# Counting edges into the adjacency matrix: two edge tiles in one PSUM bank, copied out together

## The chip, the cores and the metric

One core of a Trainium2 chip runs the whole program. The metric is the device time of one execution in microseconds, the median over the runs; lower is better.

## The reference, cut to what matters

A graph of 3125 nodes (64 features each) and 53125 edges, sorted by target node (`dst`). Six dense graph layers use the plain or weighted sum over a node's incoming edges, then five layers use edge features as well:

```python
src = concatenate([_s, _d, _loop]); dst = concatenate([_d, _s, _loop])
order = argsort(dst); src, dst = src[order], dst[order]

msg = h[src]
agg = segment_sum(msg, dst, num_segments=n)
deg = segment_sum(ones, dst, num_segments=n)
x   = x + (h @ W_self + (agg / max(deg, 1)) @ W_neigh + b)
...
msg = h[src] * e * dot_scale[l]
agg = segment_sum(msg, dst, num_segments=n)
```

## The kernel before, in words

**The matrix of counts.** The first six layers do not gather rows. The kernel first builds `adj`, which holds for each pair of nodes the number of edges between them: 128 partitions (the low seven bits of the source) by 25 source blocks by ACOLS target columns, bf16. Each neighbour sum is then a run of dense matmuls of `adj` against the features (L1190). The stage between the set-up and these matmuls is the counting stage.

**Set-up.** VectorE works out, in a long chain of instructions that each wait for the last (`link`), each edge's low and high source bits, the first and last target node of each tile of 128 edges (`first_node`, `last_node`), and four flags in `spread` (L1619 to L1637) that say whether every tile covers fewer than 12 nodes. All engines branch on the flag: if it is clear they run the narrow program, else a program that gathers rows. Then VectorE writes the per-tile tables `key`, `first_i` (L1580) and `carry_i` (L1639 to L1645), the slots of the edges for the later layers (L1649 to L1674), clears five blocks of `adj` (L1772) while ScalarE clears the other late ones (L1062), and begins to count.

**Counting.** 416 tiles in 26 rounds of 16 (`rounds`, L503: the first round is peeled, the rest are a loop on each engine). Three engines form a pipeline:

- VectorE (`hot`, L1775 to L1783) writes for eight tiles at a time the one-hots of the low source bits (`hot_low`, L1778, 128 x 1024, a ring of 16 tiles), and for each tile the one-hot of its key (`hot_key`, L1782, 128 x 300, a ring of BATCH = 8). A key is 12 x (source block) + (target - the tile's first target). A write waits until the tile eight before, and the one after that, which may read it as carry, is counted (`counted`).
- TensorE (`count_edges`, L1155) multiplies the two for a tile into one of four PSUM banks (L1168, 300 columns). A second matmul of 25 columns, 12 apart (L1171), adds the last tile's counts for the node that both tiles share (the carry). Its place in the ring of keys comes from a register; 16 of these are loaded at the start of a round (`TENSOR_LOAD`, L1158). It waits for the low one-hots, the key and, for the bank, for the copy four tiles before (`added`).
- ScalarE (`copy_counts`, L1080) copies the bank's 25 x 12 counts into `adj` at the tile's first node (L1087), a place from a register, 16 loaded at the start of a round (L1079). Each copy also waits for the copy before it.

**Beside it.** POOL scatters the edges' features to their slots, 416 indirect DMAs (L738) that begin when the slots are known. SyncE loads their sources and waits for them. After 16 of its 26 chunks POOL waits for VectorE's `diagonal_ready`, late in the third dense stage, takes the self loops off `adj` (L734), and goes on.

**After it.** VectorE waits for the last copy (`added`) and for the inputs (`loaded`), then starts the dense stages at L1831.

## Time and profile before

| | |
|---|---|
| median of three runs | 2440.89 us (2440.03 to 2442.32) |
| the profiled execution | 2435.64 us |
| its span, first to last instruction | 2433.5 us |
| TensorE, VectorE, ScalarE, POOL busy | 83%, 76%, 50%, 65% of the span |
| TensorE's granted clock, mean | 0.89 of full speed |

The span is that of the instructions in the trace; the execution's own time has a little around it. Shares of busy time are means over very different stages: the edge layers take the last 1500 us, the counting stage lies between 81 and 361 us.

### The profile page before, as it was taken

The page shows a single profiled execution, that of the slowest core. Times are in us where ns is not written, and L with a number is a line of the kernel's source. Part 1 is how long each engine was busy: PE and PEld are TensorE (multiplying, and loading weights), DVE is VectorE, ACT ScalarE, POOL GpSimd, SP SyncE. Part 2 cuts the span into 40 slices and gives each one's busy share as a digit, 9 for nine tenths or more (in the row PEclk, how much of TensorE's full clock was granted, in tenths as well). Part 3 has the DMA queues.
Part 4 walks back from the last instruction along what each step waited for, and adds up shares of the span by engine and source line. Part 5 has one row for each costly group of instructions (what it writes and reads, how often), then busy time and mean ns, then how long its engine had stood idle before and what let it go on. Part 6 is the DMA issues. An engine that isn't in the chain of part 4 may idle for free.

```text
span 2433.5 us, 63409 instructions
## 1 busy us (share of the span) xinstructions
PE 2024.0 (83%) x23587; PEld 1652.1 (68%) x23588; DVE 1848.6 (76%) x3048; ACT 1206.2 (50%) x2200; POOL 1589.1 (65%) x1444
## 2 busy tenths in 40 slices
PE   2466657778677938888887999999999999999996
PEld 0233327768677926677676888888888888888885
DVE  8766658677434167987887988889788988889786
ACT  3566661110111026777775555555555555555554
POOL 1677777100777404777765777777777777777776
PEclk7555558889788969999998999999999999999998
DMA  6111111000111013333333333333333333333332
GB/s 239 22 22 25 21 27 27 9 1 0 22 27 27 8 43 98 107 123 108 107 112 109 118 128 122 118 118 119 128 117 122 116 121 128 119 110 121 126 124 62
DMA packets 229871, 207.11 MB, mean 85 GB/s; under 512 B 135939, under 2 KB 144387, under 8 KB 228587
## 3 DMA queue, kind: packets, MB, share of 16 engines
q1 hardware_dynamic: 216299, 196.33, 26.8%
q0 software_dynamic: 13312, 7.27, 1.4%
q8 instruction: 169, 2.77, 0.5%
q14 instruction: 91, 0.75, 0.1%
HBM read 151.39 MB, written 52.13 MB: 84 GB/s over the span
## 4 chain that ended last, share of the span: by engine, by line
POOL 31%; PE 31%; ACT 15%; DVE 12%; issue 8%; ACTq 2%; DMA 1%; POOLq 1%; DVEq 0%; SPq 0%
POOL adj L767 14%; POOL adj L772 14%; PE agg_ps L1190 12%; ACT adj L1087 7%; ACT adj L951 6%; PE e_ps L1397 5%; PE agg_ps L1418 4%; PE agg_ps L1438 3%; PE z_ps L1386 3%; POOL adj L780 2%; DVE outs L1860 1%; ACTq L1079 1%; PE e_ps L1206 1%; ACT parts L1118 1%; POOL X L788 1%
## 5 line engine op out<-in xcount | busy, mean ns | idle before, releaser
L772 POOL TENSOR_TENSOR adj<-adj 128x512 bf16<-128x512 f32 x410 | 503.5, 1228 | 320.9 <-ACT adj L951 320.9
L738 POOL DMA_INDIRECT slots<-staged,slot_at x416 | 451.2, 1085 | 190.5 <-issue 130.5
L767 POOL TENSOR_TENSOR adj<-adj 128x512 f32<-128x512 f32 x410 | 531.3, 1296 | 10.2 <-ACT adj L946 9.9
L951 ACT ACTIVATE adj<-adj 128x512 bf16<-128x512 f32 x410 | 258.4, 630 | 513.5 <-POOL adj L767 511.3
L1397 PE MATMUL e_ps<-adj 128*128 128x128 f32 x3280 | 446.8, 279 | 7.8 <-DVE adj L2039 4.9
L1397 PEld LDWEIGHTS e_ps<-adj 128*128 128x128 f32 x3280 | 405.3, 192 | 37.4 <-issue 30.4
L2053 DVE SCALAR_TENSOR_TENSOR adj<-adj 128x512 f32<-128x512 f32 x410 | 393.5, 960 | 4.5 <-ACT adj L940 4.5
L1190 PE MATMUL agg_ps<-parts,adj 128*128 128x194 bf16 (+1 forms) x3750 | 336.9, 252 | 67.0 <-ACT parts L1118 67.0
L1418 PE MATMUL agg_ps<-adj 128*128 128x64 bf16 x9840 | 377.3, 193 | 0.0
L1190 PEld LDWEIGHTS agg_ps<-parts,adj 128*128 128x128 bf16 (+1 forms) x3750 | 329.5, 100 | 70.1 <-ACT parts L1118 67.9
L1438 PEld LDWEIGHTS agg_ps<-adj 128*128 128x128 fp8e4 x3280 | 260.2, 98 | 167.3 <-issue 156.8
L1418 PEld LDWEIGHTS agg_ps<-adj 128*128 128x128 fp8e4 x9840 | 362.9, 98 | 3.9
L1438 PE MATMUL agg_ps<-adj 128*128 128x192 bf16 x3280 | 348.3, 248 | 10.2 <-POOL adj L772 10.2
L2047 DVE TENSOR_TENSOR adj<-agg_ps,adj 128x512 f32<-128x512 f32 x410 | 281.0, 685 | 51.8 <-PE agg_ps L1418 41.4
L1386 PE MATMUL z_ps<-adj 64*128 64x512 f32 x820 | 275.6, 648 | 11.5 <-DMA adj<-turned_attr 10.1
L940 ACT ACTIVATE adj<-z_ps,adj 128x512 f32<-128x512 f32 x410 | 275.6, 672 | 6.2 <-PE z_ps L1386 6.2
L1168 PE MATMUL agg_ps<-X,turned_rows 128*128 128x300 bf16 x416 | 164.1, 413 | 130.4 <-ACT adj L1087 68.9
L2039 DVE TENSOR_TENSOR adj<-e_ps,adj 128x512 f32<-128x512 f32 x328 | 224.7, 685 | 52.8 <-PE e_ps L1397 52.3
L946 ACT ACTIVATE adj<-adj 128x512 bf16<-128x512 f32 x410 | 252.1, 615 | 21.7 <-DVE adj L2047 21.7
L1087 ACT ACTIVATE adj<-agg_ps 128x300 f32 x416 | 184.9, 444 | 97.4 <-PE agg_ps L1171 66.5
L1782 DVE TENSOR_SCALAR X<-iota_key,parts 128x300 bf16<-128x300 f16 x416 | 116.6, 310 | 95.4 <-PE agg_ps L1171 93.5
L1168 PEld LDWEIGHTS agg_ps<-X,turned_rows 128*128 128x128 bf16 x416 | 43.4, 104 | 209.2 <-DVE X L1782 85.5
(279 smaller groups left out, 2133.3 us busy)
## 6 DMA issues: line engine op xcount, KB each, us to landing
adj<-turned_attr SPq DMA_DIRECT2D x164, 256.0 KB, 3.0
adj<-hot_sources SPq DMA_DIRECT2D x164, 256.0 KB, 3.6
adj<-hot_targets_in SPq DMA_DIRECT2D x164, 256.0 KB, 2.6
slots<-cat SPq DMA_DIRECT2D x8, 1394.0 KB, 18.0
adj<-slots SPq DMA_DIRECT2D x41, 272.0 KB, 3.4
turned_attr<-adj SPq DMA_DIRECT2D x41, 256.0 KB, 3.4
hot_sources<-adj SPq DMA_DIRECT2D x41, 256.0 KB, 2.0
hot_targets_in<-adj SPq DMA_DIRECT2D x41, 256.0 KB, 2.5
```

The lines of the kernel that those rows point to most:

```text
L738: nc.gpsimd.indirect_dma_start(out=slots, out_offset=bass.IndirectOffsetOnAxis(ap=slot_at[:, t:t + 1], axis=0), in_=staged[:, k % 2, j, :] ...
L767: nc.gpsimd.tensor_tensor(rest_u[:, u % 2, :, :], msg_u[:, u % 2, :, :], parts_u[:, u % 3, :, 0, :], ALU.subtract).then_inc(rest_done, 1)
L772: nc.gpsimd.tensor_tensor(parts_u[:, u % 3, :, 2, :], rest_u[:, u % 2, :, :], parts_u[:, u % 3, :, 1, :], ALU.subtract).then_inc(low_done, 1)
L951: nc.scalar.activation(parts_u[:, n % 3, :, 1, :], rest_u[:, n % 2, :, :], ACT.Copy)\
L1087: nc.scalar.activation(adj[:, :, bass.ds(first[j], SPAN)], agg_ps[:, at:at + KEYS].rearrange("p (c n) -> p c n", n=SPAN), ACT.Copy)\
L1190: last = nc.tensor.matmul(agg_ps[0:m, at:at + PW], adj[:, c, lo:lo + m], parts[:, c, :], start=c == 0, stop=c == NB - 1)
L1386: nc.tensor.matmul(z_ps[:, n % 2, :], W1Z[rows_of, l, u % 2, :, :], attr_u[rows_of, q % RING, :], start=True, stop=True).then_inc(z_done, 1)
L1397: last = nc.tensor.matmul(edge_ps[:, j * P:(j + 1) * P], act_u[:, n % 2, j * P:(j + 1) * P], WE2[:, l, :, :], start=l > 0, stop=True, skip ...
L1418: last = nc.tensor.matmul(g_ps[:, k, :], hot_src[:, q % RING * 2 + u % 2, k, :], Hp[:, b, r, :], start=r == 0, stop=r == 2)
L1438: last = nc.tensor.matmul(sums_ps[:, at % 2, :], hot_dst[:, q % RING * 2 + u % 2, k, :], parts_u[:, n % 3, k, :, :], start=first, stop=ends)
L2047: V.tensor_tensor(msg_u[:, n % 2, :, :], g_ps[:, :, :], e_u[:, n % 2, :, :], ALU.mult)\
L2053: V.scalar_tensor_tensor(act_u[:, n % 2, :], y_u[:, n % 2, :], 0.1, y_u[:, n % 2, :], ALU.mult, ALU.max).then_inc(act_done, 1)
```

## The change

Tiles are counted in pairs. A bank now holds 25 blocks of 20 columns. TensorE first writes zeros to the last eight columns of each block (200 columns, from `no_carry`), counts the even tile into the first twelve, adds the carry of the pair before, and counts the odd tile into twelve columns that begin at the distance of the two tiles' first nodes, which comes from a register (`second_i`, at most 12). ScalarE copies 25 x 20 columns. `counted` and `added` now count pairs, and each round loads eight places on ScalarE and twice eight on TensorE. The flag also tests that each pair covers fewer than 20 nodes and that its second tile begins at most 12 after its first. ACOLS grows from 3136 to 3144. VectorE's one-hots stay as they were.

```diff
-ACOLS = NODES + SPAN - 1
+PAIR_SPAN = 20
+PAIR_KEYS = NB * PAIR_SPAN
+TILE_PAIRS = TILES // 2
+ACOLS = NODES + PAIR_SPAN - 1
...
-        carry_i = edge_keys[:, 3, :].bitcast(i32)
+        carry_i = edge_keys[:, 3, 0:TILE_PAIRS].bitcast(i32)
+        second_i = edge_keys[:, 3, TILE_PAIRS:TILES].bitcast(i32)
...
-                    ring = SLOTS * QUAD
+                    ring = SLOTS * QUAD // 2
...
-                        nc.scalar.activation(adj[:, :, bass.ds(first[j], SPAN)],
-                                             agg_ps[:, at:at + KEYS].rearrange("p (c n) -> p c n", n=SPAN), ACT.Copy)\
-                          .then_inc(added, 1)
+                        nc.scalar.activation(adj[:, :, bass.ds(first[j], PAIR_SPAN)],
+                                             agg_ps[:, at:at + PAIR_KEYS].rearrange("p (c n) -> p c n", n=PAIR_SPAN),
+                                             ACT.Copy).then_inc(added, 1)
...
+                    pairs = ring // 2
                     _, carry = nc.values_load_multi_w_load_instructions(
-                        carry_i[0:1, bass.ds(i * ring, ring)], engines=[pe.engine], min_val=0, max_val=NO_CARRY,
+                        carry_i[0:1, bass.ds(i * pairs, pairs)], engines=[pe.engine], min_val=0, max_val=NO_CARRY,
...
-                    for j in range(ring):
+                    _, second = nc.values_load_multi_w_load_instructions(
+                        second_i[0:1, bass.ds(i * pairs, pairs)], engines=[pe.engine], min_val=0, max_val=SPAN,
...
+                    for w in range(pairs):
+                        j = 2 * w
+                        at = w % SLOTS * BANK
                         if j % BATCH == 0:
                             pe.wait_ge(low_ready, i * (ring // BATCH) + (j // BATCH + 1))
+                        wait(pe, added, i * pairs + (w - SLOTS + 1))
                         pe.wait_ge(key_ready, i * ring + (j + 1))
-                        wait(pe, added, i * ring + (j - SLOTS + 1))
...
+                        whole = agg_ps[:, at:at + PAIR_KEYS].rearrange("p (c n) -> p c n", n=PAIR_SPAN)
+                        nc.tensor.matmul(whole[:, :, SPAN:PAIR_SPAN], hot_low[:, j, :],
+                                         no_carry[:, 0:PAIR_KEYS - KEYS], start=True, stop=True)
+                        nc.tensor.matmul(whole[:, :, 0:SPAN], hot_low[:, j, :], keys_of(j), start=True, stop=True)
+                        if not (isinstance(i, int) and i == 0 and w == 0):
+                            of = both[:, bass.ds(carry[w], KEYS)].rearrange("p (c n) -> p c n", n=SPAN)[:, :, 0]
+                            nc.tensor.matmul(whole[:, :, 0],
+                                             hot_low[:, (j - 1) % ring, :], of,
+                                             start=False, stop=True, skip_group_check=True)
+                        pe.wait_ge(key_ready, i * ring + (j + 2))
+                        nc.tensor.matmul(by_node(agg_ps[:, bass.ds(second[w] + at, PAIR_KEYS)]), hot_low[:, j + 1, :],
+                                         keys_of(j + 1), start=False, stop=True, skip_group_check=True)\
+                          .then_inc(counted, 1)
...
+            by_pair = [t.rearrange("p (w two) -> p w two", two=2) for t in (first_node, last_node)]
+            link(V.tensor_tensor(digit[:, 0:TILE_PAIRS], by_pair[1][:, :, 1], by_pair[0][:, :, 0], ALU.subtract))
+            link(V.tensor_scalar(window_f[:, 0:TILE_PAIRS], digit[:, 0:TILE_PAIRS], float(PAIR_SPAN), None, ALU.is_ge))
+            link(V.tensor_tensor(digit[:, 0:TILE_PAIRS], by_pair[0][:, :, 1], by_pair[0][:, :, 0], ALU.subtract))
+            link(V.tensor_scalar(window_f[:, TILE_PAIRS:TILES], digit[:, 0:TILE_PAIRS], float(SPAN), None, ALU.is_gt))
+            link(V.tensor_reduce(spread[:, 5:6], window_f[:, :], AX.X, ALU.max))
...
+            link(V.tensor_tensor(spread[:, 3:4], spread[:, 3:4], spread[:, 5:6], ALU.max))
...
-            link(V.tensor_scalar(carry_i[:, 1:TILES], cmp[:, 0:TILES - 1], float(NO_CARRY), None, ALU.add))
+            cmp_by_pair = cmp.rearrange("p (w two) -> p w two", two=2)
+            link(V.tensor_scalar(carry_i[:, 1:TILE_PAIRS], cmp_by_pair[:, 0:TILE_PAIRS - 1, 1], float(NO_CARRY), None,
+                                 ALU.add))
             link(V.memset(carry_i[:, 0:1], NO_CARRY))
+            link(V.tensor_tensor(second_i, by_pair[0][:, :, 1], by_pair[0][:, :, 0], ALU.subtract))
+            link(V.tensor_copy(first_i[:, 0:TILE_PAIRS], by_pair[0][:, :, 0]))
...
-                                wait(v, counted, i * ring + (j - BATCH + 1))
+                                wait(v, counted, i * (ring // 2) + ((j - BATCH) // 2 + 1))
...
-                            wait(v, counted, i * ring + (j - BATCH + 2))
+                            wait(v, counted, i * (ring // 2) + ((j + 1 - BATCH) // 2 + 1))
...
-                    v.wait_ge(added, TILES)
+                    v.wait_ge(added, TILE_PAIRS)
```

## Rows read from the trace of the kernel before

**Rows 1.** The page's chain of work that ended last, by line.

```profile
POOL adj L767 14%; POOL adj L772 14%; PE agg_ps L1190 12%; ACT adj L1087 7%; ACT adj L951 6%; PE e_ps L1397 5%; PE agg_ps L1418 4%; PE agg_ps L1438 3%; PE z_ps L1386 3%; POOL adj L780 2%; DVE outs L1860 1%; ACTq L1079 1%; PE e_ps L1206 1%; ACT parts L1118 1%; POOL X L788 1%
```

**Rows 2.** ScalarE copies by line: ns min/median/max, first and last start in us.

```profile
L1087 ACT ACTIVATE adj<-agg_ps x416: 421/424/511, 81.6 to 360.6; 128x300 f32 x139
...
L1105 ACT ACTIVATE turned_rows<-z_ps x42: 258/597/599, 397.0 to 855.1; 128x512 f32<-128x512 f32 x36, 128x128 f32<-128x128 f32 x6
```

**Rows 3.** Windows: stretch, us, busy us of each engine, granted clock, DMA.

```profile
80.00:120.00 40.00, 25.76 (x121) 12.60 (x121) 27.10 (x76) 25.59 (x58) 31.46 (x29) 0.50 0.15 23
...
320.00:360.00 40.00, 25.45 (x118) 12.20 (x118) 21.32 (x60) 26.94 (x61) 31.16 (x30) 0.50 0.20 27
```

**Rows 4.** Timeline of ScalarE, inside a round and over its end.

```profile
206.19 0.42 ACT L1087 ACTIVATE adj<-agg_ps 128x300 f32 x1 [0.17 <-PE agg_ps L1171]
206.78 0.42 ACT L1087 ACTIVATE adj<-agg_ps 128x300 f32 x1 [0.17 <-PE agg_ps L1171]
...
209.23 0.51 ACT L1087 ACTIVATE adj<-agg_ps 128x300 f32 x1 [0.17 <-ACT adj L1087]
210.82 0.42 ACT L1087 ACTIVATE adj<-agg_ps 128x300 f32 x1 [1.08 <-PE agg_ps L1171]
```

**Rows 5.** Timeline of VectorE at the end of the stage.

```profile
361.14 0.10 DVE L1831 MEMSET parts<- 128x50 bf16 x1 [6.14 <-ACT adj L1087]
```

**Rows 6.** Timeline of TensorE over the end of the same round.

```profile
207.45 0.10 PEld L1171 LDWEIGHTS agg_ps<-X,turned_rows 128*128 128x128 bf16 x1
...
209.41 0.10 PEld L1168 LDWEIGHTS agg_ps<-X,turned_rows 128*128 128x128 bf16 x1 [1.85 <-ACT adj L1087]
209.42 0.43 PE L1168 MATMUL agg_ps<-X,turned_rows 128*128 128x300 bf16 x1 [1.62 <-ACT adj L1087]
...
209.64 0.25 PE L1171 MATMUL agg_ps<-X,turned_rows 128*128 x1
...
209.74 0.43 PE L1168 MATMUL agg_ps<-X,turned_rows 128*128 128x300 bf16 x1
...
210.08 0.43 PE L1168 MATMUL agg_ps<-X,turned_rows 128*128 128x300 bf16 x1
```

**Rows 7.** VectorE's one-hots in the timeline, and the low ones by line.

```profile
80.62 1.75 DVE L1782 TENSOR_SCALAR X<-iota_key,parts 128x300 bf16<-128x300 f16 x8
...
83.42 2.22 DVE L1782 TENSOR_SCALAR X<-iota_key,parts 128x300 bf16<-128x300 f16 x8
...
205.56 0.95 DVE L1782 TENSOR_SCALAR X<-iota_key,parts 128x300 bf16<-128x300 f16 x4
...
L1778 DVE TENSOR_TENSOR turned_rows<-iota_low,parts x52: 1154/1223/1281, 79.5 to 350.7; 128x1024 bf16<-128x1024 f16 x52
```

**Rows 8.** Register loads on the sequencers of ScalarE (16, 1) and TensorE (16, 1).

```profile
L1079 ACTq TENSOR_LOAD <-parts x26: 1016/1023/1118, 79.7 to 349.9; - x26
...
L514 ACTq TENSOR_LOAD <-spread_i x1: 482/482/482, 52.9 to 52.9; - x1
...
L1158 PEldq TENSOR_LOAD <-parts x26: 1102/1108/1307, 56.6 to 348.4; - x26
...
L514 PEldq TENSOR_LOAD <-spread_i x1: 489/489/489, 52.9 to 52.9; - x1
```

**Rows 9.** Timeline of VectorE in the set-up.

```profile
35.59 0.60 DVE L1619 TENSOR_TENSOR adj<-adj 128x416 f32<-128x416 f32 x1 [0.57 <-DVE adj L1616]
36.22 0.38 DVE L1620 TENSOR_SCALAR adj<-adj 128x416 f32<-128x416 f32 x1
36.63 0.59 DVE L1621 TENSOR_REDUCE adj<-adj 128x1 f32<-128x416 f32 x1
```

**Rows 10.** Waits of POOL: for whom, us in total, times, longest.

```profile
POOL adj L734 <- DVEq L1848: 167.4, 1, 167.4
```

**Rows 11.** Windows of TensorE at the first dense matmuls: busy us, granted clock, DMA.

```profile
377.00:378.00 1.00, 0.05 (x1) 0.50 1.21 118
...
381.00:382.00 1.00, 1.00 (x15) 1.00 0.00 0
```

More of the change, by code:

```diff
@@ L209, in gnn_program @@
         window_f = carve([P, TILES])
-        spread = carve([P, 5])
+        spread = carve([P, 6])
         digit = carve([P, TILES])
@@ L1157, in count_edges @@
                     ring = SLOTS * QUAD
+                    pairs = ring // 2
                     _, carry = nc.values_load_multi_w_load_instructions(
-                        carry_i[0:1, bass.ds(i * ring, ring)], engines=[pe.engine], min_val=0, max_val=NO_CARRY,
+                        carry_i[0:1, bass.ds(i * pairs, pairs)], engines=[pe.engine], min_val=0, max_val=NO_CARRY,
                         bass_reorder=False, skip_runtime_bounds_check_because="it is a place in a ring of keys")
-                    for j in range(ring):
+                    _, second = nc.values_load_multi_w_load_instructions(
+                        second_i[0:1, bass.ds(i * pairs, pairs)], engines=[pe.engine], min_val=0, max_val=SPAN,
+                        bass_reorder=False,
+                        skip_runtime_bounds_check_because="the narrow program's second tiles begin within a tile's span")
@@ L1162, in count_edges, with by_node, keys_of @@
+                    def by_node(ap):
+                        return ap.rearrange("p (c n) -> p c n", n=PAIR_SPAN)[:, :, 0:SPAN]
+                    def keys_of(j):
+                        return hot_key[:, j % BATCH, :].rearrange("p (c n) -> p c n", n=SPAN)
+                    for w in range(pairs):
+                        j = 2 * w
+                        at = w % SLOTS * BANK
                         if j % BATCH == 0:
                             pe.wait_ge(low_ready, i * (ring // BATCH) + (j // BATCH + 1))
+                        wait(pe, added, i * pairs + (w - SLOTS + 1))
@@ L1164, in count_edges @@
                         pe.wait_ge(key_ready, i * ring + (j + 1))
-                        wait(pe, added, i * ring + (j - SLOTS + 1))
-                        to = agg_ps[:, j % SLOTS * BANK:j % SLOTS * BANK + KEYS]
-                        starts = isinstance(i, int) and i * ring + j == 0
-                        last = nc.tensor.matmul(to, hot_low[:, j, :], hot_key[:, j % BATCH, :], start=True, stop=True)
-                        if not starts:
-                            of = both[:, bass.ds(carry[j], KEYS)].rearrange("p (c n) -> p c n", n=SPAN)[:, :, 0]
-                            last = nc.tensor.matmul(to.rearrange("p (c n) -> p c n", n=SPAN)[:, :, 0],
-                                                    hot_low[:, (j - 1) % ring, :], of,
-                                                    start=False, stop=True, skip_group_check=True)
@@ L1174, in count_edges @@
-                        last.then_inc(counted, 1)
+                        whole = agg_ps[:, at:at + PAIR_KEYS].rearrange("p (c n) -> p c n", n=PAIR_SPAN)
[7 more added lines that the diff above has]
+                                             start=False, stop=True, skip_group_check=True)
```

## The prediction

> **What bounds the kernel now.** I read the page's chain of waits first. The line that the change is about, ScalarE's copy L1087, holds 7% of the span [rows 1], so the whole question lies in the counting stage, from the first copy at 81.6 us to the last at 360.6 us [rows 2]. The table of windows over that stage has no engine saturated: in 40 us ScalarE is busy 26 to 27 us, VectorE 21 to 27, TensorE 25, at half clock throughout [rows 3]. The bound has to be read from the order of events. ScalarE's copies start 0.59 us apart (206.19, 206.78), of which 0.42 is the copy and 0.17 waiting for its own last copy's semaphore, the register work and the start; at the end of a round of 16 the next copy starts 1.59 us after the last (209.23, 210.82) [rows 4]. 15 x 0.59 + 1.59 = 10.44 us. The real round is (360.6 - 81.6) / 26 = 10.73; call it 10.75, the last copy included, or 279.5 us in 26 rounds. The 3% above the sum are the copies of 0.50 us, as that of 209.23. So **ScalarE sets the pace**: its copy, its handshake and its turn. The dense stages start when it is done: VectorE stood idle 6.14 us for the last copy [rows 5].
>
> The other two sides of the ring have room. TensorE, when nothing holds it, starts a tile every 0.32 to 0.34 us (209.42, 209.74, 210.08), and lets 1.86 us pass between the end of a round's last weight load (207.55) and the next round's first (209.41) [rows 6]: 15 x 0.33 + 0.2 + 1.86 = 7.0 us. VectorE needs two low one-hots of 1.22 us and sixteen keys, which in a row take 0.22 (1.75 / 8), 0.24 (0.95 / 4) or 0.28 (2.22 / 8) us each [rows 7]; with 0.26, 2.44 + 4.16 + about 0.25 for its turn (my estimate: a few register steps of the length seen in ScalarE's handshake) = 6.85 us.
>
> **The change, part by part.**
>
> ScalarE. 208 copies of 500 columns for 416 of 300. The price comes from copies out of PSUM: 421 ns for 300 columns, 597 for 512 [rows 2]; 176 / 212 = 0.83 ns a column, so 500 columns take 0.59 us, and with the 0.17 a pair takes 0.76 (two tiles took 1.18). The load of the places is 1.02 us for 16 registers and 0.48 for one [rows 8], so 0.04 a register and about 0.75 for eight; the turn falls from 1.59 to 1.32. A round: 7 x 0.76 + 1.32 = 6.65, with the same 3%, 6.85 us.
>
> TensorE. A pair is four matmuls: 200 zero columns, 300, 25, 300, or 825 columns; at half clock (1.2 GHz) 0.69 us. From the row: two tiles 0.66, less one carry (0.10 from its start to the next start, 209.64 to 209.74 [rows 6]), plus 200 / 1.2 = 0.17: 0.73. I take 0.77, for two waits and a second register offset. Eight pairs: 6.2 us. The new wait for the second key, in the middle of a pair, holds back only that pair's last matmul. The turn gets a second register load: by 1.11 for 16 and 0.49 for one [rows 8] each load of eight is 0.78, so 0.45 more, and 0.1 for its address: 1.86 + 0.55 = 2.4 us. Bounds: 1.9 (the second load overlaps the first) and 3.05 (it costs a full 1.1).
>
> VectorE does the same work; only its waits are counted in pairs.
>
> Each side alone would thus need 6.85 (ScalarE), 6.85 (VectorE), 6.2 plus what shows of 2.4 (TensorE). What ties them is the ring of eight keys. **The loop that I expect to end last:** TensorE's sequencer is through its turn; the array does pair 0 in 0.77 and its end is seen 0.2 later; only then may VectorE write key 7 (0.26, and 0.05 to start) and the low one-hots of tiles 8 to 15 (1.22), and then keys 8 to 15 (8 x 0.26 = 2.1); the last key lets TensorE's sequencer issue pair 7 (0.1) and go into its turn (2.4). Sum: 0.97 + 0.31 + 1.22 + 2.1 + 0.1 + 2.4 = 7.1 us; with 3% for what the loops do to each other, 7.35. The array itself ends pair 7 at about 6.2 in this loop, so most of the 2.4 us turn lies beside array work: the sequencer runs ahead of the array where semaphores allow.
>
> The stage: 26 x 7.35 = 191.1 for 279.5, **-88.4 us**.
>
> Set-up. VectorE gets six instructions before the flag and loses, after it, half the width of one and gets two of 208 columns. Rows of 416 columns: 0.60 for a two-operand one, 0.38 for a scalar one, 0.59 for a reduction [rows 9]; at 208 I take 0.38 and 0.27, at one column 0.15, each with 0.03 to start. Before the flag: 2 x 0.41 + 2 x 0.30 + 0.62 + 0.18 = 2.2; after it: 0.41 + 0.30 - 0.1 = 0.6. VectorE's instructions stand back to back there, on the way to the first key, so **+2.8 us** is on the path. Wider rows of adj (3144 for 3136 columns) make zeroing and row sums 0.25% longer: 0.3 us at most.
>
> After the stage. All dense work moves up by the same 86 us, if nothing else holds it. The candidate is POOL: its first 256 scatters, then the diagonals, which wait for VectorE; it waited 167.4 us there [rows 10]. 86 us earlier it still waits 80, so it hides the 2.8 us by which its scatters start later too. After the diagonals everything moves with VectorE.
>
> **Sum.** -88.4 + 2.8 + 0.3 = -85.3 us. The profiled execution took 2435.64 us (span 2433.5); 2350.3. The median of the runs is 5.2 us above it: **2355 us**.
>
> A rule speaks against the change. In the row, the carry, whose 25 output columns lie 12 apart, takes 0.10 us from its start to the next start, and the next weight load of 0.10 explains that by itself [rows 6]; so a strided write costs between nothing extra and 4 ns a column. The Trainium skill's page "PSUM — Partial Sum Buffer", section "Specifications (TRN2)", says that any access pattern that isn't contiguous slows matmuls significantly. By it the sum would be that of the first rival, since all 825 columns of a pair are now written so, for 50 of two tiles before. I take nothing extra in the sum, because here the runs are 8 and 12 columns long and the gap has another cause.
>
> **The rivals.**
>
> 1. *Writes in runs are slow, and the kernel gets slower.* Before, the 300 columns are one run; after, they are 25 runs of 12 with gaps. If each column of these cost 4 ns, a pair would take 3.3 us, a round 26.4 and the stage 686 us: 2851. It decides from about 1.35 us a pair (8 x 1.35 = 10.8 us, the round of before), or 1.6 ns a column; a price of 2 ns gives a pair of 1.65, a round of 13.2 and 2508 us, which I take for this case. For it: no row has such a write. Against it: the upper end rests only on a gap that the weight load fills. Chance 5%.
> 2. *TensorE is the bound.* Either its sequencer does not get ahead of the array, so that the turn shows whole (6.2 + 2.4 = 8.6 less 0.2: 8.4 us, 2383), or only the start of each run costs (25 x 3.2 ns = 0.08 on each of three matmuls, a pair of 1.01, a round of 8.1 to 9.0: 2375 to 2398). For it: the 1.86 us gap of the array in every round. Against: in that gap the array had run dry because ScalarE had held the sequencer back. Chance 21%.
> 3. *The hand-over is shorter, and ScalarE's copy stays the bound.* The array would be busy for nearly the whole round. In the dense stage the clock went from 0.50 to 1.00 about three us after dense matmuls began [rows 11]. At full clock pair 0 takes 0.4 and the loop 6.75; then ScalarE and VectorE at 6.7 to 6.85 decide: 26 x 6.8 = 177, 2341. For it: the counting stage ran at 0.50 with array work of 325 columns (0.27 us) per 0.59 us, and it would now be 0.69 in about 0.9. The Trainium skill's page "TensorE: Matmul & The Clock Gate", section "Part 1: The HAM clock gate", says that the gate follows how busy the array has lately been; by that rule, the rise in [rows 11] agrees. Chance 22%.
> 4. *It doesn't do what it says:* the wider test fails and the gathered program runs, or POOL or a load holds the dense stages and gives the gain back. In the reference's inputs the last node of a pair is at most 18 above its first and the test fails from 20; POOL has 80 us. Chance 2%, of which half a result within 0.2%.
>
> **How the numbers follow.** The forecast has 50%, rival 3 22%, rival 2 21%, rival 1 5%, rival 4 2%. 0.2% is 4.9 us, about what a measurement can tell from no change. Faster by more: 0.5 + 0.22 + 0.21 + 0.01 = 0.94; within 0.01; slower 0.05. The range for 8 in 10 takes in rival 3 down to 2336 and rival 2 up to 2390; with turn bounds of 1.9 and 3.05 us the forecast's own case is 2341 to 2372.
>
> **What would show it.** ScalarE: 208 copies of 0.59 us, 0.76 apart when it is held by nothing, and rounds near 7.35. TensorE: a turn of about 2.4 us between issue and issue, with two loads near 0.78. VectorE: idle before key 7 and before tile 8's one-hots. First key some 2.8 us later. POOL's wait for the diagonals near 80 us. I am wrong if a pair's four matmuls, unhindered, take over 0.9 us, if the gap of the array at the turn is above 2 us, or if the last copy comes later than 285 us.

## The result

The changed kernel takes **2339.79 us** (median of four runs, 2338.44 to 2341.09); the kernel before, run beside it, 2440.46 (2438.15 to 2442.32). The ratio is 0.9589, 95% interval 0.9578 to 0.9600: 100.7 us less. The forecast was 2355 with a range of 2336 to 2390, so the time lies inside the range, 15 us under the forecast and near the lower end. The profiled execution took 2338.44 us, its span 2336.6.

**The profile after.** First the copies by line (name, count, ns min/median/max, first and last start in us), then the register loads of ScalarE and TensorE's two, of the kernel after:

```profile
L1091 ACT ACTIVATE adj<-agg_ps x208: 587/592/685, 85.1 to 259.5; 128x500 f32 x104
```

```profile
L1083 ACTq TENSOR_LOAD <-parts x26: 537/548/569, 82.7 to 253.0; - x26
...
L1163 PEldq TENSOR_LOAD <-parts x26: 588/592/733, 59.6 to 251.5; - x26
...
L1166 PEldq TENSOR_LOAD <-parts x26: 587/588/602, 60.2 to 252.2; - x26
```

The stage from first to last copy lasts 259.5 - 85.1 = 174.4 us where it lasted 279.0 [rows 2]: 6.71 us a round for 10.73. The copy costs what the sum had, 0.59 us. The loads of eight cost less than it had: 0.55 us on ScalarE and 0.59 on TensorE, for 0.75 and 0.78.

The windows of the kernel after over the stage (stretch, us, busy us of TensorE, its weight loads, VectorE, ScalarE and POOL, granted clock, DMA):

```profile
84.00:124.00 40.00, 29.89 (x191) 17.76 (x191) 35.74 (x114) 28.94 (x48) 31.77 (x28) 0.91 0.12 19
124.00:164.00 40.00, 27.02 (x192) 14.71 (x192) 34.53 (x108) 29.21 (x49) 30.96 (x30) 1.00 0.20 27
...
204.00:244.00 40.00, 27.79 (x192) 16.48 (x192) 34.04 (x108) 29.23 (x47) 30.16 (x29) 0.91 0.20 26
```

Two things stand out beside [rows 3]: VectorE is now the busiest, 34 to 36 us of 40, and the granted clock is 0.9 to 1.0 where it was 0.50. Still no engine is full, so the order of events has to be read again. One round of the kernel after in the timeline (start, length, engine, line, idle before it and what ended it):

```profile
205.39 0.10 PEld L1185 LDWEIGHTS agg_ps<-X,turned_rows 128*128 128x128 bf16 x1 [2.16 <-DVE X L1815]
205.40 0.26 PE L1185 MATMUL agg_ps<-X,turned_rows 128*128 128x200 bf16 x1 [1.93 <-DVE X L1815]
...
205.49 0.29 PE L1187 MATMUL agg_ps<-X,turned_rows 128*128 128x300 bf16 x1
...
205.62 0.21 PE L1190 MATMUL agg_ps<-X,turned_rows 128*128 x1
...
206.16 0.69 ACT L1091 ACTIVATE adj<-agg_ps 128x500 f32 x1 [0.70 <-PE agg_ps L1194]
206.19 0.36 DVE L1815 TENSOR_SCALAR X<-iota_key,parts 128x300 bf16<-128x300 f16 x1 [0.86 <-PE agg_ps L1194]
...
206.47 1.21 DVE L1811 TENSOR_TENSOR turned_rows<-iota_low,parts 128x1024 bf16<-128x1024 f16 x1
...
207.61 1.75 DVE L1815 TENSOR_SCALAR X<-iota_key,parts 128x300 bf16<-128x300 f16 x8
...
207.95 0.26 PE L1185 MATMUL agg_ps<-X,turned_rows 128*128 128x200 bf16 x1 [0.37 <-DVE X L1815]
...
208.46 0.26 PE L1185 MATMUL agg_ps<-X,turned_rows 128*128 128x200 bf16 x1
...
209.01 0.26 PE L1185 MATMUL agg_ps<-X,turned_rows 128*128 128x200 bf16 x1
...
209.55 0.26 PE L1185 MATMUL agg_ps<-X,turned_rows 128*128 128x200 bf16 x1
...
209.88 0.10 PEld L1194 LDWEIGHTS agg_ps<-X,turned_rows 128*128 128x128 bf16 x1
...
211.71 0.68 ACT L1091 ACTIVATE adj<-agg_ps 128x500 f32 x1 [0.17 <-ACT adj L1091]
212.14 0.10 PEld L1185 LDWEIGHTS agg_ps<-X,turned_rows 128*128 128x128 bf16 x1 [2.16 <-DVE X L1815]
212.15 0.26 PE L1185 MATMUL agg_ps<-X,turned_rows 128*128 128x200 bf16 x1 [1.94 <-DVE X L1815]
```

This is the loop that the prediction wrote down, with other sizes. (Its turn is the time in which TensorE branches back and loads its registers for the next round.) Pair 0 starts at 205.40, and VectorE sits until 206.19 for its end: 0.79 us. Key 7 takes 0.28 to the next start, the low one-hots 1.14. At 207.61 keys 8 and 9 are written, and TensorE, idle for them, starts pair 4 at 207.95: 0.34. From there the keys, 0.22 us each, run ahead of TensorE, whose pairs start 0.51 to 0.55 us apart, though their 825 columns are 0.34 us at full clock; the last weight load of the round ends at 209.98, 2.03 us on. Then come 2.16 us of turn, and the array stands idle for 1.94 of them. 0.79 + 0.28 + 1.14 + 0.34 + 2.03 + 2.16 = 6.74, and the round is 212.15 - 205.40 = 6.75.

VectorE at the end of the stage, and POOL's wait for the diagonals (for whom, us, times, longest), in the kernel after:

```profile
260.19 0.10 DVE L1864 MEMSET parts<- 128x50 bf16 x1 [3.11 <-ACT adj L1091]
```

```profile
POOL adj L738 <- DVEq L1881: 80.3, 1, 80.3
```

The dense stages start at 260.2 where they started at 361.1 [rows 5]: 100.9 us earlier. POOL still waits 80.3 us for the diagonals (167.4 before [rows 10]), so it gave nothing back. For the edge layers I read one matmul that all of them use, by line, in the kernel after:

```profile
L1419 PE MATMUL e_ps<-adj x3280: 270/275/470, 822.1 to 2313.1; 128*128 128x128 f32 x193
```

Its first start was at 924.3 us in the kernel before and its last at 2410.1, so they moved by 102.2 and 97.0 us: the layers took 1485.8 us before and 1491.0 after. Between these two profiles, this is the only place where a noticeable part of the gain was lost. But the profiled execution of before (2435.64) was 4.8 us faster than its median and that of after (2338.44) only 1.4 us: the medians differ by 100.7 us, as much as the start of the dense stages, so that a loss there is not shown for the usual execution.

### The profile page after: what moved, and what is told of

The parts are those of the page before. It is cut to its first block, busy times and chain, and to the rows that moved or that the text cites. A ratio compares the mean times of both kernels' runs of the same rounds, so it can differ in the third digit from the quotient of the medians.

```text
span 2336.6 us, 62436 instructions
## 1 busy us (share of the span) xinstructions
PE 1971.2 (84%) x23587; PEld 1639.4 (70%) x23588; DVE 1826.7 (78%) x3056; ACT 1149.0 (49%) x1992; POOL 1573.8 (67%) x1444
## 4 chain that ended last, share of the span: by engine, by line
PE 35%; POOL 34%; DVE 14%; ACT 9%; issue 7%; DMA 1%; POOLq 1%; DVEq 0%; SPq 0%; ACTq 0%
POOL adj L771 15%; POOL adj L776 15%; PE agg_ps L1212 12%; ACT adj L955 7%; PE e_ps L1419 5%; PE agg_ps L1440 4%; PE agg_ps L1460 3%; PE z_ps L1408 3%; POOL adj L784 2%; PE agg_ps L1194 2%; DVE X L1815 2%; DVE outs L1893 1%; PE agg_ps L1185 1%; PE agg_ps L1187 1%; PE e_ps L1228 1%
## 5 line engine op out<-in xcount | busy, mean ns | idle before, releaser
L742 POOL DMA_INDIRECT slots<-staged,slot_at x416 | 435.3, 1046 | 193.0 <-issue 130.2
L1109 ACT ACTIVATE turned_rows<-z_ps 128x512 f32<-128x512 f32 (+1 forms) x42 | 23.1, 550 | 322.7 <-PE z_ps L1220 322.7
L1913 DVE TENSOR_REDUCE cat<-agg_ps 128x256 f32<-128x768 f32 (+1 forms) x42 | 36.6, 872 | 184.4 <-PE agg_ps L1212 183.7
L2113 DVE TENSOR_REDUCE adj<-agg_ps 128x64 f32<-128x192 f32 x250 | 87.8, 351 | 115.3 <-PE agg_ps L1460 114.2
L1091 ACT ACTIVATE adj<-agg_ps 128x500 f32 x208 | 127.6, 613 | 50.8 <-PE agg_ps L1194 26.3
```

The costliest lines, as they stand in the source:

```text
L742: nc.gpsimd.indirect_dma_start(out=slots, out_offset=bass.IndirectOffsetOnAxis(ap=slot_at[:, t:t + 1], axis=0), in_=staged[:, k % 2, j, :] ...
```

## The experiments

Each kernel ran beside the kernel before on the same chip; a ratio is always to the kernel before on that chip, and kernels from different chips are best compared by these ratios. **H** below is the theory of the prediction, theory A in the expectations of the runs on the changed kernel: the hand-over loop just read ends last. The rivals are ScalarE's own work (copies, handshake, turn), TensorE, VectorE's own work, and the clock.

One table serves several of them. It is worked out from the starts of all copies in the timeline of one profiled execution, 208 in each kernel. Its columns are the seven spacings inside a round, added up, and the spacing over the turn (both as means over the rounds), their sum, and the stage from first to last copy. The changed kernel's two profiles differ by 0.4 us in the stage.

| kernel | seven spacings | turn | round | stage, us |
|---|---|---|---|---|
| after | 5.48 | 1.28 | 6.76 | 174.4 |
| after, run again | 5.47 | 1.30 | 6.77 | 174.8 |
| fixed second tile | 5.48 | 1.20 | 6.68 | 172.4 |
| half low one-hots | 5.47 | 1.20 | 6.67 | 172.3 |
| copy of 300 | 4.48 | 2.31 | 6.79 | 174.2 |
| both cuts | 4.47 | 1.31 | 5.78 | 148.8 |
| no zero matmul | 5.48 | 1.39 | 6.87 | 177.1 |
| wide zeros | 5.55 | 1.31 | 6.86 | 177.1 |
| ahead | 5.49 | 1.06 | 6.55 | 169.3 |
| ahead, wide zeros | 5.55 | 1.04 | 6.59 | 170.3 |
| ahead, copy of 300 | 4.56 | 1.78 | 6.34 | 163.2 |

(The stage has 26 rounds of spacings but 25 turns, so stage / 26 is a little under the round.)

**The copy cut to 300 columns.** The copy takes 12 of each 20 columns; the counts in the other eight are left out.

```diff
-nc.scalar.activation(adj[:, :, bass.ds(first[j], PAIR_SPAN)],
-                     agg_ps[:, at:at + PAIR_KEYS].rearrange("p (c n) -> p c n", n=PAIR_SPAN),
+nc.scalar.activation(adj[:, :, bass.ds(first[j], SPAN)],
+                     agg_ps[:, at:at + PAIR_KEYS].rearrange("p (c n) -> p c n", n=PAIR_SPAN)[:, :, 0:SPAN],
```

> ScalarE copies only 12 of the 20 columns of each block (300 of 500; the odd tile's counts beyond the twelfth column are left out), so a copy should take 0.42 us for 0.59. Theory A (the hand-over loop binds: TensorE's sequencer turn, pair 0, key 7, the low one-hots of tiles 8 to 15, keys, the last pairs): rounds stay at 6.65 to 6.7 us, the stage from the first to the last copy at 174 us, total within 2 us of 2340. Theory B (ScalarE's copy is the bound, as rival 3 had it): ScalarE's round falls by 8 x 0.17 = 1.4 us and the round falls until VectorE's 6.1 us decides, the stage to 160 us, total about 2325.

Measured: 2337.90 us, ratio 0.9592 (0.9570 to 0.9614); stage 174.2 us, as before the cut. ScalarE in the timeline of this kernel:

```profile
204.32 0.43 ACT L1091 ACTIVATE adj<-agg_ps 128x300 f32 x1 [0.17 <-ACT adj L1091]
204.92 0.42 ACT L1091 ACTIVATE adj<-agg_ps 128x300 f32 x1 [0.17 <-ACT adj L1091]
207.11 0.51 ACT L1091 ACTIVATE adj<-agg_ps 128x300 f32 x1 [1.77 <-PE agg_ps L1194]
207.79 0.49 ACT L1091 ACTIVATE adj<-agg_ps 128x300 f32 x1 [0.17 <-ACT adj L1091]
```

ScalarE gained 1.0 us in its seven spacings and lost all of it in its turn, idle for TensorE's pair 0. So ScalarE's work alone is not the bound of the changed kernel. Something else holds the round at the same length, as H has it; the next two runs cut the loop itself.

**The second tile at a fixed place.** The second register load goes, and the odd tile is counted at column 4; so its counts stand in wrong columns.

```diff
-_, second = nc.values_load_multi_w_load_instructions(second_i[0:1, bass.ds(i * pairs, pairs)], ...
...
-nc.tensor.matmul(by_node(agg_ps[:, bass.ds(second[w] + at, PAIR_KEYS)]), hot_low[:, j + 1, :],
+nc.tensor.matmul(by_node(agg_ps[:, at + 4:at + 4 + PAIR_KEYS]), hot_low[:, j + 1, :],
```

> The odd tile is placed at a fixed 4 columns instead of a register's (its counts land in the wrong columns), and the second register load of a round is gone. Theory A: TensorE's turn falls from 2.16 us by one load of 0.59 and its address of 0.1 to about 1.45; the loop falls to 6.0 us, and the round stops where ScalarE's own sum lies, 7 x 0.76 + 1.2 = 6.5 us: stage 169 us, total about 2335. Theory B (ScalarE): no change, 2340. Theory C (the register-placed output itself is dear): besides the turn, the four matmuls of a pair start more than 0.1 us closer together inside a round.

Measured: 2339.22 us, ratio 0.9599 (0.9583 to 0.9615), so no gain that the time can tell; stage 172.4, 2.0 us less, where 169 was expected. ScalarE of this kernel, over a turn:

```profile
203.68 0.59 ACT L1091 ACTIVATE adj<-agg_ps 128x500 f32 x1 [0.17 <-ACT adj L1091]
204.87 0.68 ACT L1091 ACTIVATE adj<-agg_ps 128x500 f32 x1 [0.60 <-PE agg_ps L1190]
205.72 0.66 ACT L1091 ACTIVATE adj<-agg_ps 128x500 f32 x1 [0.17 <-ACT adj L1091]
```

A load of 0.59 us was taken from the loop, and a round got only 0.08 shorter. Something else ends at 6.68 us: by the same starts of copies, most turns of this kernel are 1.18 to 1.20 us, and never less but for the peeled first round. That is ScalarE's own turn, and 5.48 + 1.19 = 6.67 is ScalarE's own round, not the 6.5 of the expectation. Theory C holds beside it: the first pairs of a round start 0.455 us apart here (median), for 0.57 and 0.555 in the kernel after.

**Half of the low one-hots.** VectorE compares 64 of 128 values; half the counts are left out. It also gets one memset ahead of the stage.

```diff
-V.tensor_tensor(hot_low[:, j:j + BATCH, :], bc(iota_low[:, :], 1, BATCH),
+V.tensor_tensor(hot_low[:, j:j + BATCH, 0:P // 2], bc(iota_low[:, 0:P // 2], 1, BATCH),
```

> The low one-hots are written for 64 of 128 low bits (the other half of the edges is not counted), so that instruction should take 0.65 us for 1.22. Theory A: one of the two lies on the loop, which falls by 0.57 us; the round stops at ScalarE's 6.5 us: stage 169 us, total about 2335. Theory B: no change. Theory D (VectorE's whole busy time binds): the round falls by 2 x 0.57 = 1.1 us, total 2312.

Measured: 2338.31 us, ratio 0.9591 (0.9575 to 0.9608); stage 172.3, for 169 expected. The low one-hots by line:

```profile
L1813 DVE TENSOR_TENSOR turned_rows<-iota_low,parts x52: 620/686/695, 83.7 to 252.7; 128x512 bf16<-128x512 f16 x52
```

0.53 us came off the loop once a round, 1.07 us off VectorE's work, and the round went to 6.67: the same ScalarE bound as in the run before. Two different cuts of the loop meeting the same 6.67 is what tells ScalarE from a loss inside the loop.

**The kernel before with more array work.** A third matmul of 300 columns per tile, into a bank that nothing reads.

```diff
+nc.tensor.matmul(z_ps[:, j % 2, 0:KEYS], hot_low[:, j, :], hot_key[:, j % BATCH, :], start=True, stop=True)
 last = nc.tensor.matmul(to, hot_low[:, j, :], hot_key[:, j % BATCH, :], start=True, stop=True)
```

> The kernel before, with a third matmul of 300 columns per tile into a bank that nobody reads. Array work per tile rises from 325 to 625 columns; I expect the granted clock of the counting stage at 1.00 for much of it instead of 0.50. Theory A (before, ScalarE's copy, handshake and turn set the round of 10.75 us, and the clock plays no part in it): total within 3 us of before, stage 279 us. Theory E (a good part of the gain of 101 us is the clock alone): total falls by 5 us or more.

Measured: 2439.58 us (ten runs), ratio 1.0007 (0.9997 to 1.0016). Its windows:

```profile
84.00:124.00 40.00, 28.72 (x181) 14.79 (x180) 25.18 (x69) 26.65 (x61) 30.86 (x31) 0.87 0.20 27
124.00:164.00 40.00, 29.55 (x186) 15.47 (x184) 26.00 (x69) 26.15 (x60) 31.68 (x28) 0.87 0.16 25
```

The extra matmuls lifted the granted clock from 0.50 [rows 3] to 0.87, and the stage stayed at 278.6 us. So TensorE, at either clock, did not bound the kernel before, and the gain of the change is not the clock's. (The changed kernel at half clock, below, also keeps nearly all of it: its stage is 177.1 us.)

**The kernel after, run again.**

> The changed kernel again, beside the next ones on one chip: 2340 us, stage 174 us from the first to the last copy, rounds of 6.7 us, 7.0 where a round begins at half clock. Theory F (4 us of the gain are lost again in the edge layers, because everything lies earlier): the time from the first to the last matmul of the edge layers is again about 1491 us for 1486 of before. Theory G (that is scatter between executions): it differs from 1491 by some us.

Measured: 2342.55 us (2338.86 to 2344.70), ratio 0.9596 (0.9583 to 0.9609); stage 174.8. The edge layers took 1493.4 us, where 1491.0 was read above.

**Both cuts at once:** the copy of 300 and the fixed second tile; it leaves out and misplaces what those two do.

> Both cuts together: the second tile at a fixed place with no second register load, and copies of 12 of 20 columns (both leave counts out or misplace them). Alone the first gave a stage of 172.4 us, the second 174.2 (174.4 without either). Theory A2 (loop and ScalarE's copies stand within 0.1 us of each other, so that either cut alone meets the other): together the loop is 6.7 - 0.7 = 6.0 us, ScalarE's round 5.2, and VectorE's work of 6.1 us decides: stage 160 us, total 14 us under the changed kernel. Theory D (VectorE binds already at 6.6): stage 172.

Measured: 2316.54 us, ratio 0.9494 (0.9479 to 0.9508); stage 148.8, where 160 was expected. Alone the cuts gave 0.2 and 2.0 us of stage, together 25.6 to 26.0. Its windows:

```profile
84.00:124.00 40.00, 27.93 (x223) 17.91 (x223) 40.00 (x126) 24.61 (x56) 31.47 (x29) 1.00 0.16 25
124.00:164.00 40.00, 26.76 (x224) 17.24 (x224) 40.00 (x127) 24.67 (x56) 31.47 (x29) 1.00 0.16 21
```

Two bounds 0.1 us apart hid each other, and with both gone VectorE is full, 40.00 of 40 us, in all but the last of the stage. Its floor is thus the round of 5.78 us: two low one-hots at 1.14 from start to start and 16 keys at 0.22. The prediction had put VectorE at 6.85, the expectation at 6.1.

**No zero matmul.** The matmul that writes the 200 zero columns is left out. The output stays right without it, so that no old counts of those columns reach it; the zeros are work that the result does not need here.

```diff
-nc.tensor.matmul(whole[:, :, SPAN:PAIR_SPAN], hot_low[:, j, :],
-                 no_carry[:, 0:PAIR_KEYS - KEYS], start=True, stop=True)
```

> The matmul that writes zeros to 200 columns is left out (the last columns of a block then hold old counts). Array work falls from 825 to 625 columns a pair. At a given clock a pair takes 0.08 to 0.17 us less of the array and about 0.1 less of TensorE's sequencer, so theory A expects the loop 0.1 to 0.3 us shorter and the stage at ScalarE's 172 us, unless the granted clock is lower because the array does less: then rounds of 7.0 us become more frequent, and the stage stays at 174 or rises to 180.

Measured: 2343.93 us, ratio 0.9608 (0.9593 to 0.9623), which the time can't tell from the kernel after; stage 177.1, 2.3 us longer than with the matmul (174.8). One of its windows, and the array over a turn in its timeline:

```profile
124.00:164.00 40.00, 29.38 (x143) 15.82 (x143) 33.62 (x107) 28.53 (x47) 31.01 (x30) 0.50 0.16 21
```

```profile
143.44 0.47 PE L1192 MATMUL agg_ps<-X,turned_rows 128*128 128x300 bf16 x1
145.68 0.43 PE L1185 MATMUL agg_ps<-X,turned_rows 128*128 128x300 bf16 x1 [1.77 <-DVE X L1813]
```

Without this matmul the array fell back to half clock (0.50, 1.2 GHz) and stayed there, and a round got longer, not shorter: 6.87 us for 6.76. Rounds of the kernel after that begin at half clock take 6.98 us (below), so at the same clock the missing matmul saves some 0.1 us; the slower matmuls cost more than that. The price of the clock in the loop is real, and small.

**Zeros over all 500 columns** (complete): the first matmul zeroes the bank whole, and the even tile is added.

```diff
-nc.tensor.matmul(whole[:, :, SPAN:PAIR_SPAN], hot_low[:, j, :],
-                 no_carry[:, 0:PAIR_KEYS - KEYS], start=True, stop=True)
-nc.tensor.matmul(whole[:, :, 0:SPAN], hot_low[:, j, :], keys_of(j), start=True, stop=True)
+nc.tensor.matmul(agg_ps[:, at:at + PAIR_KEYS], hot_low[:, j, :],
+                 both[:, NO_CARRY:NO_CARRY + PAIR_KEYS], start=True, stop=True)
+nc.tensor.matmul(whole[:, :, 0:SPAN], hot_low[:, j, :], keys_of(j), start=False, stop=True,
+                 skip_group_check=True)
```

> The zeros are written to all 500 columns of the bank by one matmul and the even tile is added to them: the same number of instructions, 1125 columns a pair for 825. Theory H (the clock follows the array's work, and a round that begins at half clock costs 0.26 us): the granted clock is 1.00 in all of the stage but its start, no round of 7.0 us is left (5 to 7 of 25 in the changed kernel), stage 1 to 2 us shorter, 173 us, total unchanged within its scatter. Theory I (array time matters by itself): stage 3 us or more longer, as a pair has 0.12 us more array work at full clock.

Measured: 2342.20 us, ratio 0.9611 (0.9595 to 0.9627); stage 177.1, 2.3 to 2.7 us longer than with the narrow zeros and not the 173 that theory H of this run had. The clock did stay up (0.91, 1.00, 1.00 and 0.96 in four windows of 40 us), but 300 more columns are 0.125 us more for pair 0 at full clock (300 / 2.4), and the round grew by 0.10 (6.86 for 6.76). Warming the array with work is no gain here.

**Ahead** (complete): the cuts of the loop made without leaving anything out. The low one-hots get a ring of 32 tiles in other memory and are written ahead of key 7, so that they no longer wait behind it (VectorE first waits until that memory is free); TensorE's places, carry and second in turn, come in one load of 16; two rounds form one turn of each loop. Its core:

```diff
-hot_low = turned_rows[:, :, :].rearrange("p a b -> p (a b)").bitcast(bf16).rearrange("p (s k) -> p s k", k=P)
+hot_low = cat[:, :, :].rearrange("p a b -> p (a b)").bitcast(bf16)[:, 0:2 * SLOTS * QUAD * P]\
+    .rearrange("p (s k) -> p s k", k=P)
...
-_, carry = nc.values_load_multi_w_load_instructions(
-    carry_i[0:1, bass.ds(i * pairs, pairs)], engines=[pe.engine], min_val=0, max_val=NO_CARRY,
...
-_, second = nc.values_load_multi_w_load_instructions(
...
+_, places = nc.values_load_multi_w_load_instructions(
+    places_i[0:1, bass.ds(tile0, ring)], engines=[pe.engine], min_val=0, max_val=NO_CARRY,
...
+carry = places[0::2]
...
-rounds(pe, count_edges, True)
+double_rounds(pe, count_edges)
...
+        low(0)
+        for j in range(2 * ring):
+            if j % BATCH == BATCH - 1 and j + 1 < 2 * ring:
+                low((j + 1) // BATCH)
+            wait(v, counted, i * ring + ((j + 1 - BATCH) // 2 + 1))
```

> The changed kernel, complete, with what the loop theory points to: the places of carry and second tile interleaved and loaded at once, the low one-hots in a ring of 32 tiles (in cat's memory) and written before key 7 instead of after it, two rounds to one turn of the loops. Theory A: key 7's wait no longer delays the low one-hots (1.2 us off the loop), so ScalarE alone sets the round at 6.5 to 6.6 us: stage 169 to 171 us, total 3 to 5 us under the changed kernel. Theory D (VectorE's busy time binds): stage stays at 174.

Measured: 2333.09 us (2332.26 to 2334.61), ratio 0.9564 (0.9551 to 0.9577), against 2342.55 of the kernel after on the same chip: 9.5 us less, more than expected, and faster than both kernels. The stage, at 169.3, came out as expected. ScalarE of this kernel over a turn:

```profile
208.32 0.68 ACT L1102 ACTIVATE adj<-agg_ps 128x500 f32 x1 [0.17 <-ACT adj L1102]
209.57 0.66 ACT L1102 ACTIVATE adj<-agg_ps 128x500 f32 x1 [0.58 <-PE agg_ps L1206]
210.40 0.59 ACT L1102 ACTIVATE adj<-agg_ps 128x500 f32 x1 [0.17 <-ACT adj L1102]
```

The seven spacings did not move. The turns did: most are near 0.88 or near 1.12 us in turn, where in the kernel after none was under 1.19 but that of the peeled first round. Every second turn now lacks the branch of ScalarE's loop; that this is what the 0.24 us were is my reading. Three things were changed at once, and no run tells their shares apart. The stage is 5.5 us shorter (169.3 for 174.8). The two profiled executions differ by 10.1 us; of the other 4.6, 3.2 lie in the edge layers, which took 1490.2 us where the kernel after on this chip took 1493.4; why they vary so is open (below).

**Ahead, with the copy of 300** (the counts in eight of 20 columns left out again):

> The kernel with the low one-hots written ahead, with copies of 12 of 20 columns (the counts beyond are left out). Theory A: in e8_ahead ScalarE alone set the round of 6.51 us (stage 169.3 us); with a copy of 0.42 us VectorE's work decides, as where both cuts were made (5.72 us a round): stage 150 to 155 us, total 2316 to 2320. If something else (TensorE's turn) still bound at 6.5: stage 169.

Measured: 2327.92 us, ratio 0.9547 (0.9532 to 0.9561); stage 163.2, not the 150 to 155 expected. A miss: I took VectorE's floor to be next, and it was busy 38 us of 40, not 40. Its weight loads in the timeline, those with idle time over a turn:

```profile
141.22 0.10 PEld L1197 LDWEIGHTS agg_ps<-X,cat 128*128 128x128 bf16 x1 [1.53 <-DVE X L1831]
...
147.52 0.10 PEld L1197 LDWEIGHTS agg_ps<-X,cat 128*128 128x128 bf16 x1 [1.91 <-DVE X L1831]
...
153.52 0.10 PEld L1197 LDWEIGHTS agg_ps<-X,cat 128*128 128x128 bf16 x1 [1.54 <-DVE X L1831]
```

The starts are 6.30 and 6.00 us apart. TensorE's own round of eight pairs at some 0.55 and a turn of 1.5 to 1.9 comes to 5.9 to 6.3, near the mean round of 6.34, and VectorE's is at 5.78. So TensorE may be the next bound, but no run took its work away in this version: this is a reading and not shown.

**Ahead, with the wide zeros** (complete):

> The complete kernel of e8_ahead with the wide zeros of e11. ScalarE sets the round, so the clock should not matter: stage 169 us, total within 2 us of e8_ahead's 2333. If half-clock rounds cost there too, up to 3 us less.

Measured: 2336.62 us, 3.5 above ahead where at most 2 was expected, ratio 0.9577 (0.9564 to 0.9590); stage 170.3, and the clock at 0.96 to 1.00 up to 244 us. No better than ahead (2333.09; the intervals of the ratios overlap, from two chips): the clock shows no gain there either.

Not tried: ScalarE's wait for its own last copy, 0.17 us per pair, since two copies may write the same columns and taking the wait away alone would be a race.

## Why the prediction was right, and where it missed

**The bound before: right.** ScalarE's copies, handshake and turn set the pace. More array work and a higher clock changed nothing, and halving the number of copies took 104.6 us off the stage. No run cut ScalarE's work alone in the kernel before; that the turn of 1.59 us is its own is read from the trace, where the next round's first tile is counted at 209.89 (209.64 + 0.25 [rows 6]) and the copy starts only at 210.82 [rows 4].

**ScalarE: the copy right, the turn mis-sized.** 0.59 us a copy as computed from 300 and 512 columns. Seven spacings were put at 5.32 us, with the 3% for the longer copies 5.48, and 5.48 was measured. The turn was put at 1.32, with the 3% 1.36, and is 1.19 at its usual shortest. So ScalarE's own round is 6.67 for 6.85. That this is also the sum without the 3% (6.65) is chance: 0.16 more in the spacings, 0.13 less in the turn.

**TensorE's turn: mis-sized.** 2.16 us for 2.4. The row that shows it is the load of eight, 0.59 us, where a straight line between one register (0.49) and sixteen (1.11) [rows 8] gave 0.78. The cost of a load is not straight in its registers. The two loads alone would take 0.38 off; the rest of the turn was 0.14 dearer than the sum had it. The bound of 1.9 for an overlapped second load was right to keep: 2.16 lies inside the bounds.

**The pair, and the step over to VectorE: mis-sized by the clock.** The likeliest case held half clock; rival 3's clock came true. 0.79 + 0.28 us for 0.97 + 0.31. At half clock the pair was sized well: the rounds that begin so have pairs 0.68 to 0.71 us apart (198.41, 199.09, 199.80 for their first matmuls), for 0.73 to 0.77. At full clock a pair is not halved with it, as rival 3 had it (0.4), but takes 0.48 to 0.57. In the kernel after, the first pair of the stage, and the start of a round at half clock:

```profile
84.18 0.46 PE L1187 MATMUL agg_ps<-X,turned_rows 128*128 128x300 bf16 x1
84.43 0.50 PE L1194 MATMUL agg_ps<-X,turned_rows 128*128 128x300 bf16 x1
...
198.41 0.34 PE L1185 MATMUL agg_ps<-X,turned_rows 128*128 128x200 bf16 x1 [1.91 <-DVE X L1815]
198.55 0.46 PE L1187 MATMUL agg_ps<-X,turned_rows 128*128 128x300 bf16 x1
198.80 0.25 PE L1190 MATMUL agg_ps<-X,turned_rows 128*128 x1
```

Of 24 rounds of the loop five begin so (at 177.90, 198.41, 218.82, 232.52 and 246.22) and last 6.98 us on average; the other 19 last 6.72. So a start at half clock goes with 0.26 us more a round.

**One-hots: right as a sum.** From the start of the low ones to TensorE's last issue the prediction had 1.22 + 2.1 + 0.1 = 3.42 us, and the round shows 1.14 + 0.34 + 2.03 = 3.51. But what fills the last two microseconds is TensorE's sequence of pairs, 0.51 to 0.55 us apart, and not the keys at 0.22. The prediction also had most of the turn lie beside array work. That was wrong, though no term of the sum: the array stood idle for 1.94 of the turn's 2.16 us, since at full clock it was done with the pairs as fast as they were issued.

**The allowance of 3% for the loops' effect on each other: not there.** 6.75 was the loop and 6.71 the stage's average.

Together: 0.21 less on pair 0 and key 7, 0.09 more on the one-hots, 0.24 less on the turn, 0.25 of allowance, and 0.03 between this round and the average: 7.35 - 6.71 = 0.64 us, times 26 is 16.6 us: the miss of the stage (174.4 for 191.1). The terms missed both ways, and the one on the one-hots hid a little of the others.

**What ends last: right, but by 0.1 us.** The prediction named the hand-over loop and gave rival 3, in which ScalarE and VectorE decide after the clock has risen, 22%. Loop 6.75, ScalarE 6.67: the copy of 300 shows that ScalarE doesn't decide, and the two cuts of the loop show that it stands right behind. In eight of the 24 rounds of the loop, ScalarE's turn is at its own 1.19 to 1.21 us, so there its own work is a bound too. Rival 3 was right on the clock and close on the time (2341), wrong on VectorE, whose floor is 5.78. Its loop of 6.75 is the measured one by luck in part: it had pair 0 at 0.6 with the 0.2 for 0.79, and the turn at 2.4 for 2.16. Rival 2 was half right. The turn does show nearly whole, as the idle array says (1.04 to 1.96 us at the turn, and 2.06 once, where the prediction had set 2 as a sign of being wrong). But with the pairs at 0.48 to 0.57 us TensorE's own round is some 6.4 us, not 8.4, and the loop with VectorE ends later.

**Rival 1 fell.** With the granted clock at 0.50 the 300 columns in runs of 12 take 198.80 - 198.55 = 0.25 us to the next start, 0.83 ns a column, what 1.2 GHz gives without a gap; at 1.00 they take 205.62 - 205.49 = 0.13 us, and 300 / 2.4 is 0.125. The Trainium skill's page "PSUM — Partial Sum Buffer", section "Specifications (TRN2)", says that access patterns that aren't contiguous slow matmuls significantly; these rows don't bear it out for runs of 12 columns, and the measurement decides.

**Set-up: right.** Two rows of the kernel after, of the pair's new tests:

```profile
36.39 0.38 DVE L1643 TENSOR_TENSOR adj<-adj 128x208 f32<-128x208 f32 x1
36.80 0.27 DVE L1644 TENSOR_SCALAR adj<-adj 128x208 f32<-128x208 f32 x1
```

They are the sizes taken for 208 columns. The first key comes at 83.63 for 80.62, +3.0 us for +2.8. The first copy comes 3.5 us later; that this further half microsecond is the pair's second key and matmuls is my reading.

**After the stage.** POOL as predicted (80.3 us of wait). The edge layers took 5.2 us longer than in the profile before. The sum named no such term. The sum also took over 5.2 us from the profiled execution to the median of the kernel before; here that step was 1.4 us, which makes 3.8 of the 15 us and is scatter between executions. The whole, in the profiled executions: -85.3 predicted; -16.2 in the stage (-104.6 for -88.4; the stage of before was 279.0, not the 279.5 of the sum), +0.4 on the first copy (+3.5 for +3.1), +0.2 from the last copy to the dense start, +4.0 from there to the end (5.2 in the edge layers, the rest gained around them) and -0.3 around the span give -97.2, as measured (2338.44 - 2435.64).

**What stays open** is these edge layers. The kernel before gave 1485.8 us (and 1488.9 with the extra matmul), kernels of the changed kind 1490.0 to 1494.1 in ten profiles and 1496.9 with both cuts. The layers' code was not touched by the diff. The profiles show that 1 to 8 us are given back there (11 with both cuts), and not why. With one profile of each kernel, and that of before from an execution 4.8 us under its median, a part of this may be scatter.

## What to carry to other kernels

When the share of busy time shows no engine full, write the round down as a loop of events, with the sizes from one timeline, and do the same for each engine's own round. Where two of these loops end within a few per cent of each other, cutting one shows nothing: cut both before you call a cost harmless. Work that makes the array wait less also changes its clock; price every matmul at both levels. An allowance needs a row that shows what it is for: that for the longer copies had one and came true, that for what the loops do to each other had none and didn't.

## What the runs showed of the hardware that I had not expected

**A register load from SBUF costs little more for eight registers than for one.** 0.48 us for one on ScalarE and 0.49 on TensorE [rows 8], 0.55 and 0.59 for eight, 1.02 and 1.11 for sixteen [rows 8]. Two loads of eight cost about what one of sixteen does.

**Less array work made a stage slower.** With the zero matmul the granted clock was 0.9 to 1.0, without it 0.50 after the first 40 us, and the stage was 2.3 us longer for less work. In the kernel before a third matmul took the clock from 0.50 to 0.87. The Trainium skill's page "TensorE: Matmul & The Clock Gate", section "Part 1: The HAM clock gate", says that the clock follows how busy the array has lately been; by that rule, both pairs of kernels agree in direction: the one that gave the array more work had the higher clock.

**A place from a register costs TensorE about 0.1 us.** Matmuls of the zeros in the kernel with both cuts, whose odd tile stands at a fixed column:

```profile
141.92 0.26 PE L1181 MATMUL agg_ps<-X,turned_rows 128*128 128x200 bf16 x1 [1.15 <-DVE X L1811]
142.36 0.26 PE L1181 MATMUL agg_ps<-X,turned_rows 128*128 128x200 bf16 x1
142.81 0.26 PE L1181 MATMUL agg_ps<-X,turned_rows 128*128 128x200 bf16 x1
```

Pairs start 0.44 to 0.45 us apart there, and 0.51 to 0.55 in the kernel after (208.46, 209.01, 209.55), at the same clock and with the same four matmuls, whose 825 columns take 0.34. At full clock TensorE's sequence of instructions sets its pace here, and not the array. The array's idle time at the turn is 1.15 us for 1.9, so the second load and its registers cost at least some 0.75 us a turn in all; in that kernel the array waits for VectorE's key, so the turn itself may be shorter still.
